# Rank rows of a token-shift tower spread by transfers, its gate by ScalarE's SiLU, and a new order of all stages

### Which function is being tuned?

```python
h = W[x] + A[x] @ B
x = layernorm(h)                                  # 512 features
delta = shift_by_one(x) - x
z = tanh((x + delta * mu_x) @ Wx1)                # 5 mixes of 32 rank rows
mus = einsum('blnr,nrd->blnd', z, Wx2)            # 5 mixes of 512
r, w, k, v, g = (x + delta * mus[i]) @ (Wr, Ww1.., Wk, Wv, Wg)
decay = exp(-exp(tanh(w) @ Ww2 + bw))
# scan over time: S = S * decay + k v, o = r (S + bonus k v), 32 heads
o = ((o - mean) * rsqrt(var + eps) * gn_w + gn_b) * (g * sigmoid(g))
h = h + o @ Wo
h = h + layernorm(h) @ binarised(w_ffn).T + bias
```

### Which lines change?

The selection matmuls, their selection matrix and ScalarE's copies of their results go. SyncE's queue now spreads z: for each of the four mixes two transfers, each of which reads 32 rows of the high or the low part and writes every row to two partitions; the gate's mix, formerly copied in one transfer, is spread in the same way. Wx2 comes with every row doubled to match. The low part of the gate's rank rows is formed on GpSimd by a subtraction in place of VectorE's fused operation. The gate g * sigmoid(g) is ScalarE's SiLU from the bank, in place of ScalarE's tanh of g/2 and VectorE's (tanh + 1) * g, for which the norm's weights had been halved. The list of stages is new as a whole, with 151 entries in place of 153; of the old list only lines with removed stages are shown.

```diff
-NC_MU, NC_U, NC_BW, NC_GW, NC_GB, NC_FB, NC_LOW = 0, 4, 6, 8, 12, 16, 20
+NC_MU, NC_U, NC_BW, NC_GW, NC_GB, NC_FB, NC_LOW, NC_ODD = 0, 4, 6, 8, 12, 16, 20, 21
...
-    ("sp_spread", 0, -16), ("pe_zr", 1, -11), ("act_c", 3, -39), ("dv_h2", 1, -35), ("dv_mus", 6, -33), ("pe_proj", 0, -11),
-    ("act_zr", 0, -38), ("gp_kv", 4, -38), ("dv_mus", 7, -33), ("sp_spread", 1, -16), ("pe_agT", 0, -10),
...
-    ("dv_gate", 1, -33), ("act_mx0", 0, -37), ("gp_sq", 0, -38), ("dv_prod", 0, -33), ("pe_red", 2, -12), ("act_f", 0, -40),
...
-    ("pe_fT", 1, -13), ("dv_zg", 0, -32), ("gp_gather", 0, -35), ("act_c", 1, -38), ("dv_prod", 2, -33), ("pe_z", 0, -10),
...
-    ("dv_mus", 3, -32), ("act_sq", 0, -39), ("dv_lora", 1, -31), ("pe_zr", 0, -10), ("dv_scan", 6, -33),
...
+    ("dv_h2", 1, -35), ("pe_yT", 0, -12), ("act_v", 0, -46), ("sp_z", 1, -20), ("gp_kv", 0, -57), ("dv_scan", 10, -34),
+    ("pe_yT", 1, -12), ("act_v", 1, -46), ("dv_scan", 11, -34), ("sp_spread", 6, -21), ("dv_mus", 6, -33),
+    ("gp_kv", 1, -57), ("pe_red", 1, -11), ("act_c", 0, -46), ("dv_mus", 7, -33), ("pe_red", 2, -11), ("dv_prod", 3, -34),
+    ("act_yT", 0, -48), ("sp_z", 2, -20), ("gp_sq", 0, -58), ("dv_mus", 8, -33), ("pe_ffn", 0, -12), ("act_yT", 1, -48),
+    ("dv_mus", 9, -33), ("sp_spread", 7, -21), ("pe_ffn", 1, -12), ("gp_kv", 2, -57), ("dv_prod", 4, -34),
+    ("act_mx0", 0, -45), ("dv_scan", 12, -34), ("pe_z", 0, -9), ("sp_spread", 8, -21), ("act_f", 0, -48),
+    ("dv_prod", 5, -34), ("gp_gather", 0, -55), ("pe_fT", 0, -12), ("dv_yl", 0, -35), ("act_f", 1, -48), ("dv_yl", 1, -35),
+    ("sp_z", 3, -20), ("pe_fT", 1, -12), ("gp_add", 0, -56), ("dv_scan", 13, -34), ("act_z", 0, -45), ("pe_red", 3, -11),
+    ("dv_scan", 14, -34), ("sp_z", 0, -20), ("act_c", 1, -46), ("dv_scan", 15, -34), ("gp_kv", 3, -57), ("pe_pg", 0, -10),
+    ("dv_prod", 6, -34), ("act_d", 0, -46), ("sp_spread", 9, -21), ("pe_pg", 1, -10), ("dv_prod", 7, -34),
+    ("gp_add", 1, -56), ("act_store", 0, -48), ("dv_ob", 0, -34), ("pe_mus", 0, -9), ("sp_spread", 10, -21),
+    ("dv_out", 0, -35), ("act_c", 2, -46), ("pe_var", 0, -11), ("gp_gate", 0, -58), ("dv_out", 1, -35), ("dv_zl", 0, -32),
+    ("act_sq", 0, -47), ("sp_spread", 11, -21), ("pe_proj", 4, -10), ("dv_ob", 1, -34), ("gp_zg", 0, -56),
+    ("act_th", 0, -46), ("pe_mus", 1, -9), ("dv_scan", 0, -33), ("sp_zg", 0, -20), ("dv_scan", 1, -33), ("pe_proj", 0, -9),
+    ("act_th", 1, -46), ("gp_kv", 4, -57), ("dv_scan", 2, -33), ("pe_mus", 2, -9), ("sp_spread", 12, -21),
+    ("act_rg", 0, -47), ("dv_scan", 3, -33), ("dv_mus", 0, -32), ("gp_add", 2, -56), ("pe_bs", 0, -10), ("act_y", 0, -47),
+    ("dv_mus", 1, -32), ("sp_spread", 13, -21), ("pe_agT", 0, -8), ("dv_scan", 4, -33), ("act_t2", 0, -45),
+    ("gp_kv", 5, -57), ("dv_scan", 5, -33), ("pe_w2", 0, -9), ("sp_spread", 14, -21), ("act_agT", 0, -44),
+    ("dv_on", 0, -34), ("pe_lora", 0, -8), ("gp_kv", 6, -57), ("dv_mus", 2, -32), ("act_bs", 0, -46),
+    ("sp_spread", 15, -21), ("dv_mus", 3, -32), ("pe_proj", 1, -9), ("act_ew", 0, -45), ("dv_ruk", 0, -33),
+    ("gp_bonus", 0, -57), ("pe_wo", 0, -11), ("sp_spread", 0, -20), ("dv_mus", 4, -32), ("act_s1", 0, -44),
+    ("dv_mus", 5, -32), ("pe_wo", 1, -11), ("gp_add", 3, -56), ("dv_agl", 0, -31), ("act_c", 3, -46), ("sp_spread", 1, -20),
+    ("pe_xT", 0, -8), ("dv_prod", 0, -33), ("act_n1", 0, -44), ("dv_lora", 0, -31), ("gp_delta", 0, -55), ("pe_xT", 1, -8),
+    ("sp_spread", 2, -20), ("dv_lora", 1, -31), ("act_k", 0, -45), ("pe_mus", 3, -9), ("dv_prod", 1, -33),
+    ("gp_kv", 7, -57), ("sp_spread", 3, -20), ("act_xT", 0, -44), ("dv_scan", 6, -33), ("pe_pv", 0, -9),
+    ("dv_scan", 7, -33), ("act_s2", 0, -47), ("pe_mus", 4, -9), ("gp_mix0", 0, -55), ("dv_prod", 2, -33),
+    ("sp_spread", 4, -20), ("dv_h2", 0, -34), ("act_xT", 1, -44), ("pe_pv", 1, -9), ("dv_scan", 8, -33), ("gp_add", 4, -56),
+    ("sp_spread", 5, -20), ("act_n2", 0, -47), ("pe_red", 0, -10), ("dv_scan", 9, -33),
...
-    ("pe_zr", 0): ["zr0"], ("pe_zr", 1): ["zr1"], ("pe_mus", 0): ["mu0a", "mu0b"], ("pe_mus", 1): ["mu1a", "mu1b"],
+    ("pe_mus", 0): ["mu0a", "mu0b"], ("pe_mus", 1): ["mu1a", "mu1b"],
...
-        z0_high = sb("z0_high", [P, TB], F32R)
-        z0_low = sb("z0_low", [P, TB], F32R)
+        z0 = sb("z0", [P, 2, TB], F32R)
+        zg = sb("zg", [P, 2, TB], F32R)
...
+        z_in = [sem(f"rank_rows_spread{m}") for m in range(4)]
...
             def copy_gate_rank(n, _):
 
-                sp.wait_ge(v_zg, n.times(1, 1))
-                sp.dma_start(zs[0:GLO, MIX_G, :].bitcast(F32), zs[GLO:P, MIX_G, :].bitcast(F32)).then_inc(zg_in, 16)
-
-            whole_run({"sp_spread": spread, "sp_zg": copy_gate_rank})
+                sp.wait_ge(p_zg, n.times(1, 1))
+                if n.off > 0:
+                    filled(sp, n + -1, "mu3b")
+                for part in range(2):
+                    sp.dma_start(zs[part * GLO:(part + 1) * GLO, MIX_G, :].bitcast(F32),
+                                 zg[GLO:GLO + RLO, part:part + 1, :].bitcast(F32).to_broadcast([RLO, 2, TB])).then_inc(zg_in, 16)
+
+            def spread_z(n, m):
+
+                if n.off > 0:
+                    filled(sp, n + -1, f"mu{MIXES.index(m)}b")
+                emptied(sp, n, "z")
+                for part in range(2):
+                    sp.dma_start(zs[part * GLO:(part + 1) * GLO, m, :].bitcast(F32),
+                                 z0[m * RLO:(m + 1) * RLO, part:part + 1, :].bitcast(F32).to_broadcast([RLO, 2, TB])).then_inc(z_in[m], 16)
+
+            whole_run({"sp_z": spread_z, "sp_spread": spread, "sp_zg": copy_gate_rank})
...
+            def split_gate_rank(n, _):
+
+                emptied(pool, n, "pw")
+                nc.gpsimd.tensor_tensor(zg[:, 1, :], t2[:, :], zg[:, 0, :].bitcast(F32), ALU.subtract)\
+                    .then_inc(p_zg, 1)
...
                 wait(pool, a_y, t.times(1, 1))
+                for i in range(2):
+                    emptied(pool, t, f"pg{i}")
                 nc.gpsimd.tensor_tensor(yT[:, :, :], yT[:, :, :], gate[:, t.off % 2, :, :], ALU.mult).then_inc(p_y, 1)
...
-            nc.scalar.mul(gn_half[:, :], vec_s[:, NC_GW:NC_GW + 2 * VT], 0.5).then_inc(c_gn, 1)
-            act.wait_ge(c_gn, 1)
-            act.wait_ge(c_k, 1)
-            nc.scalar.activation(rank_sel[:, :, :], zeros, ACT.Copy).then_inc(c_rank, 1)
-            act.wait_ge(c_rank, 1)
-            for m in range(4):
-                ins = nc.scalar.activation(rank_sel[:, 2 + 4 * m:4 + 4 * m, :], ident[:, m * RLO:(m + 1) * RLO].rearrange("p (q r) -> p q r", q=1)
-                                           .to_broadcast([P, 2, RLO]), ACT.Copy)
-            ins.then_inc(c_rank, 1)
...
             def z_tanh(n, _):
 
                 if n.off > 0:
-                    filled(act, n + -1, "zr1")
+                    for m in range(4):
+                        act.wait_ge(z_in[m], n.times(32))
                 w = filled(act, n, "z")
-                nc.scalar.activation(z0_high[:, :], w[:, 0:TB], ACT.Tanh).then_inc(a_z, 1)
+                nc.scalar.activation(z0[:, 0, :], w[:, 0:TB], ACT.Tanh).then_inc(a_z, 1)
                 act.wait_ge(a_z, n.times(2, 1))
                 nc.scalar.activation(w[:, 0:TB], w[:, 0:TB], ACT.Tanh).then_inc(a_z, 1)
-
-            def z_rows(n, i):
-                if n.off > 0:
-                    filled(act, n + -1, ("mu4b", "mu2b")[i])
-                take(n, f"zr{i}", zs[:, 2 * i:2 * i + 2, :], lambda w: w[:, :].rearrange("p (m t) -> p m t", m=2))
 
             def decay_tanh(n, _):
                 if n.off > 0:
                     filled(act, n + -1, "w2")
-                    filled(act, n + -1, "mu3b")
+                    act.wait_ge(zg_in, n.times(32))
                 take(n, "pw", t2[:, :], lambda w: w[:, 0:TB], ACT.Tanh, last=False)
-                take(n, "pw", zs[GLO:P, MIX_G, :], lambda w: w[GLO:P, 0:TB], ACT.Tanh)
+                take(n, "pw", zg[:, 0, :], lambda w: w[:, 0:TB], ACT.Tanh)
...
-            def gate_tanh(n, i):
+            def gate_silu(n, i):
                 if i == 0:
 
                     wait(act, p_y, n.times(1, -1))
-                w = filled(act, n, f"pg{i}")
-                nc.scalar.activation(gate[:, n.off % 2, 2 * i:2 * i + 2, :], w[:, :].rearrange("p (m t) -> p m t", m=2),
-                                     ACT.Tanh, scale=0.5).then_inc(a_th, 1)
+                take(n, f"pg{i}", gate[:, n.off % 2, 2 * i:2 * i + 2, :], lambda w: w[:, :].rearrange("p (m t) -> p m t", m=2), ACT.Silu)
...
-                                               bias=gn_half[:, VT + m:VT + m + 1], scale=gn_half[:, m:m + 1])
+                                               bias=vec_s[:, NC_GB + m:NC_GB + m + 1], scale=vec_s[:, NC_GW + m:NC_GW + m + 1])
...
-                for m, low in ((slice(0, MIX_G), low_w), (slice(MIX_G, MIX_G + 1), low_z)):
-                    ins = nc.vector.scalar_tensor_tensor(wx2_s[:, m, :], wx2_s[:, m, :].bitcast(F32), low[:, 0:1], wx2_in[:, m, :],
```

(99 more changed lines are left out.)

### What did one profiled run look like?

The page is one execution under the profiler, slowest core; times in us unless marked ns, Lnnn a source line. Parts: engine busy times, 40 slices in busy tenths (PEclk is TensorE's granted clock), DMA queues, the critical chain, the costliest instruction groups (busy, mean ns, idle before and its releaser), DMA issues.

```text
span 1660.6 us, 27940 instructions
## 1 busy us (share of the span) xinstructions
PE 1571.7 (95%) x9504; PEld 1217.5 (73%) x9504; DVE 1500.4 (90%) x2358; ACT 1062.1 (64%) x2121; POOL 1357.1 (82%) x722
## 2 busy tenths in 40 slices
PE   2789999999999999999999999999999999999964
PEld 1567778877777887777778777777877777787742
DVE  4389999999999999999999999999999999999981
ACT  4336666767666676766667676666767666677443
POOL 3578888988888898888889888888988888898750
PEclk9789999999999999999999999999999999999997
DMA  8244655544455464446555544555554456555430
GB/s 269 52 75 82 132 121 112 128 99 96 107 130 122 111 129 101 95 106 129 125 112 126 104 97 107 125 130 111 122 104 99 104 123 131 113 120 108 88 81 13
DMA packets 169451, 184.48 MB, mean 111 GB/s; under 512 B 19424, under 2 KB 154208, under 8 KB 169184
## 3 DMA queue, kind: packets, MB, share of 16 engines
q1 hardware_dynamic: 155488, 144.95, 43.2%
q0 software_dynamic: 5120, 20.98, 4.6%
q10 hardware_dynamic: 8704, 16.78, 2.8%
HBM read 29.53 MB, written 16.78 MB: 28 GB/s over the span
## 4 chain that ended last, share of the span: by engine, by line
PE 85%; ACT 4%; POOL 4%; DMA 2%; issue 2%; SPq 2%; DVE 1%; POOLq 0%; DVEq 0%; ACTq 0%
PE W L882 33%; PE W L1047 14%; PE W L1060 7%; PE O L1031 7%; PE R L882 6%; PE W L954 4%; PE W L968 4%; PE W L889 3%; SPq L351 2%; PE W L1069 2%; POOL kv L432 2%; PE W L1019 1%; PE W L1011 1%; DMA vB<-vT 1%; PE W L908 1%
## 5 line engine op out<-in xcount | busy, mean ns | idle before, releaser
L829 DVE TENSOR_TENSOR_SCAN state<-DK,state,kv 128x256 f32<-128x256 f32 x1024 | 688.7, 729 | 20.9 <-POOL kv L432 19.8
L432 POOL TENSOR_TENSOR kv<-vB,kT 128x1024 f32<-128x1024 f32 x256 | 604.9, 2370 | 23.8 <-DMA vB<-vT 16.5
L421 POOL TENSOR_TENSOR mx<-mx,xT 128x1024 f32<-128x1024 f32 x160 | 349.6, 2186 | 153.5 <-DVE mx L803 153.2
L839 DVE TENSOR_TENSOR state<-state,R 128x1024 f32<-128x1024 f32 x256 | 303.7, 1207 | 23.0 <-PE R L882 22.0
L1047 PE MATMUL W<-wo_s,yT 128*128 128x512 f32 x512 | 235.5, 604 | 8.0 <-POOL yT L454 8.0
L882 PE MATMUL W<-mx,wg_s 128*128 128x256 f32 x1024 | 231.9, 380 | 0.0
L882 PE MATMUL W<-mx,wv_s 128*128 128x256 f32 x1024 | 226.3, 379 | 0.1
L803 DVE TENSOR_TENSOR mx<-W,delta 128x512 f32<-128x512 f32 x320 | 209.6, 680 | 14.3 <-PE W L954 14.3
L882 PEld LDWEIGHTS W<-mx,wg_s 128*128 128x128 f32 x1024 | 195.1, 191 | 26.7
L882 PEld LDWEIGHTS W<-mx,wv_s 128*128 128x128 f32 x1024 | 192.2, 190 | 25.1 <-issue 0.3
L1047 PEld LDWEIGHTS W<-wo_s,yT 128*128 128x128 f32 x512 | 96.2, 197 | 108.5 <-issue 99.8
(11 more groups left out here) (111 smaller groups left out, 2901.9 us busy)
## 6 DMA issues: line engine op xcount, KB each, us to landing
vB<-vT SPq DMA_DIRECT2D x1024, 128.0 KB, 3.3
out_h<-h ACTq DMA_DIRECT2D x32, 512.0 KB, 5.0
zs<-zs SPq DMA_DIRECT2D x32, 64.0 KB, 1.9
state<-in_wx SPq DMA_DIRECT2D x1, 1280.0 KB, 8.4
wv_s<-in_wv SPq DMA_DIRECT2D x1, 1024.0 KB, 17.0
state<-in_w_ffn_t SPq DMA_DIRECT2D x1, 1024.0 KB, 21.9
state<-in_w_ffn SPq DMA_DIRECT2D x1, 1024.0 KB, 24.5
h<-in_tok,idx_u POOLq DMA_INDIRECT x64, 6.0
```

The costliest lines, as they stand in the source:

```text
L421: nc.gpsimd.tensor_tensor(m, m, xT[:, n.off % 2, :, 1:TB + 1], ALU.add).then_inc(p_add, 1)
L432: nc.gpsimd.tensor_tensor(kv[:, at:at + 2, :, :], vB[:, slot:slot + 2, :, :], kT[:, j.off % 2:j.off % 2 + 1, :, :].to_broadcast([P, 2, HH, ...
L829: ins = nc.vector.tensor_tensor_scan(state[:, v, hh, 1:TB + 1], d_t[:, hh, :], kv[:, v % KVRING, hh, :], state[:, v, hh, 0:1], ALU.mult, A ...
L839: nc.vector.tensor_tensor(s, s, R[:, :].rearrange("p (m a t) -> p m a t", m=1, a=HH).to_broadcast([P, 2, HH, TB]), ALU.mult)\
```

### How long did it take before?

| | before |
|---|---|
| time, median of 3 | 1663.07 us (1660.99 to 1665.45) |
| time of the profiled execution | 1662.42 us |
| its span | 1660.6 us |
| TensorE (PE) busy | 1571.7 us, 95% |
| VectorE (DVE) busy | 1500.4 us, 90% |
| GpSimd (POOL) busy | 1357.1 us, 82% |
| ScalarE (ACT) busy | 1062.1 us, 64% |
| instructions | 27940 |
| chain that ended last | PE 85%; ACT 4%; POOL 4%; DMA 2%; issue 2%; SPq 2%; DVE 1% |
| DMA | 184.48 MB, mean 111 GB/s |

### Did it help?

Run time went up by 0.76%.

| | before | after |
|---|---|---|
| time, median | 1664.08 us (6 runs) | 1675.8 us (6 runs, 1673.95 to 1679.78) |
| ratio | | 1.0076, 95% interval 1.0064 to 1.0089 |
| span of the profiled execution | 1660.6 us | 1672.2 us |
| TensorE, VectorE busy | 1571.7, 1500.4 us | 1553.0, 1449.0 us |
| GpSimd, ScalarE busy | 1357.1, 1062.1 us | 1377.8, 1078.5 us |

What follows compares the result with a forecast made beforehand. TensorE was taken to set the pace, staying about 3.5% ahead of VectorE after the change. 1663 us less 78 us of selection matmuls gave 1585 us, plus 12 us of waits 1597 us, range 1580 to 1640 us.

Steps and rivals of the forecast that it cites:

- 78 us of TensorE's work less: On TensorE, removing the selection matmuls that spread the rank rows saves 44.8 + 33.2 = 78.0 us, 2.44 us a block.
- 12 us of new waits: VectorE, GpSimd and the queue run in fixed orders, so waits add 0.3 to 0.5 us a block, 12 us.
- VectorE next, 4% behind: In the long middle, TensorE sets the pace and each matmul microsecond removed counts, until VectorE, 4% behind, takes over.
- the new path: From z through two tanh passes, VectorE's split and a 1.9 us transfer; some 9 us of TensorE's work should cover it.
- the strongest way to the other side: In the one transfer queue, rank rows or spreads come 3.5 us late a block: TensorE waits 112 us, about 1700 us; slower 0.12.
- The gate's part: VectorE loses 58.3 us of gate product and split; GpSimd gains 23 us; ScalarE has no net change, with 41 us table loads.

### Why was the prediction wrong?

The forecast was 1597 us: 78 us of TensorE's work less, 12 us of new waits. The measured time was 1675.8 us, 12 us more than before. Two terms were wrong: what the removed matmuls would give, which is the larger, and what the transfers would cost.

The 78 us were the busy time of the selection matmuls, which in fact held TensorE for 31 us, and a second limit stood so close that less than that was to be had: with the matmuls simply left out of the kernel before, it took 1657.64 us, 6.4 us less. Nor does the changed kernel get far below the time before when the transfers that replace them are left out after the first block: it took 1655.83 us, with TensorE busy 299.7 us of 300.

What made the kernel slower in place of a little faster is the other 20 us, from 1655.83 to 1675.8 us. The transfers go through SyncE's one queue, where an issue takes 0.6 to 0.7 us, and so close a loop from TensorE through VectorE's scans and its split of z, GpSimd's products, the queue and the landing back to TensorE, which is longer than a block of TensorE's work. With only the two transfers of mix v (the rank rows of the value projection) moved to ScalarE's queue, bytes unchanged, the changed kernel took 1658.12 us, 18 us less.

Of the 79 us between forecast and result, by the figures below over 32 blocks, about 47 us are the price of the matmuls, 16 us the new order on TensorE, 10 us the loop beyond the 12 us allowed for waits, and 6 us the end of the run.

- **The removed matmuls were priced by their busy time, 78.0 us.** Their mean durations, 373 and 281 ns, overlap with those of their neighbours. In the chain of waits of the kernel before, a block's second four of them follow one another in 0.12 us:

```profile
815.59 0.12 PE W L938
815.71 0.12 PE W L940
815.83 0.12 PE W L938
815.95 0.12 PE W L940
816.07 0.36 PE W L968
```

  Eight a block at 0.12 us hold TensorE for 0.96 us, 30.7 us in 32 blocks. The forecast counted 2.44 us a block. With these matmuls left out, TensorE's busy time in a block, overlaps counted once, fell by 0.91 us, from 48.26 to 47.35 us, which agrees. The Trainium skill says, on its page Perfetto Trace Analysis, under Identifying the Most-Contended Engine, that matmul busy time is not a good measure of how close a kernel is to roofline, because matmuls are pipelined. That the busy time of single matmuls does not price their removal either is what the rows here show: 78.0 us busy for 30.7 us of stream.

- **TensorE was taken for the only limit, with VectorE next, 4% behind.** With the selection matmuls left out of the kernel before, in its own order, the time fell by only 6.4 us, to 1657.64 us, and a block from 48.31 to 48.10 us. TensorE was then busy 1181 us of 1200 and VectorE 1156, so neither was full. By the chain of waits the next limit was the loop ScalarE's v, the queue of value spreads, their landing, GpSimd's products and mixes, TensorE. Busy shares don't show such a loop: SyncE has no row among the busy engines.

- **What stays on TensorE was taken to cost the same in the new order.** Where the transfers don't bind, the changed kernel needs 47.85 us a block. The kernel before without the 0.96 us of selection would need 48.31 - 0.96 = 47.35 us of TensorE, and 47.35 us is also its busy time in a block when the selection is left out. So the new order costs TensorE 0.5 us a block, half of what was gained. The chain of the changed kernel without the transfers shows where:

```profile
713.94 0.67 PE W L925 x4
714.61 1.13 PE W L990 x4
```

  Four shift matmuls take 0.67 us behind the 64-column projection and the bonus sums 1.13 us; before, they took 0.47 to 0.48 and, in most blocks, 0.87 us. The value projection, cut in two by a shift matmul, takes 7.1 us in place of 6.9. That the changes of form between neighbours cost this is argued from the pieces; no run isolated it.

- **Nine microseconds of TensorE's work were said to cover the new path.** That was worked out for the first mix, which comes in time, and with a transfer of 1.9 us. The third, mix v, is issued 7 us after the first, behind ten other issues, and in two blocks of the chain its transfer landed after 5.8 and 6.5 us; the median of all transfers of z from 300 to 1500 us is 4.2 us. This is the mechanism named as the strongest way to the other side; its size was taken as 3.5 us a block for TensorE, and the loop in fact stood 0.68 us above TensorE's work (48.53 against 47.85 us). The forecast's 12 us for all waits would have been 0.4 us a block.

- **The drain was left out.** From the last block's first matmul to the end it is 172.7 us after and 166.3 us before. The variants of the changed kernel that run at TensorE's pace (transfers of z left out, their low part left out, or mix v's on ScalarE's queue) have 170.5 to 173.2 us, the kernel before without selection 165.5 us. So it goes with the new order, and is 6.4 of the 11.6 us by which the span grew. The new order also moves this matmul against the other stages of its block; how much of the 6.4 us that accounts for was not taken apart.

The sum by block: 48.31 - 0.96 (selection) + 0.50 (order on TensorE) + 0.68 (loop through the queue) = 48.53 us. The 0.50 is what is left between the other figures, so that the sum closes proves nothing by itself.

- **The gate's part was priced nearly rightly, and nothing here shows that it mattered.** SiLU brought one table load of 1.28 us a block and GpSimd's subtraction 0.73 us, as forecast; VectorE lost 51 us where 58 were forecast, and ScalarE gained 16 us where no change was forecast. None of these engines was full. No run undid the gate's part by itself.

Two things stay open. With all parts of the change put into the order of the kernel before, it took 1789.23 us; there the transfers' places were chosen for the test, and SiLU stood between other tables, so it shows that the old order has no room for them at these places, not what their best places would give. And putting all of z first in the queue took 1705.56 us, because the value spreads, then issued behind z, came late to GpSimd: they were as urgent as z. Whether another order of this one queue would do as well as the second queue was not tried.

### What carries over to other kernels?

Price a matmul that is to go by the step it adds to the stream (0.12 us here), not by its busy time (0.28 to 0.37 us), and look for the loop that stands next behind the full engine: a run with the work simply left out costs little and showed here that only 6 us were to be had. When work moves from an engine to transfers, count the issues on the queue (here 42 a block at 0.6 to 0.7 us), find what stands ahead of each one that a full engine waits for, and give that one another queue with idle time before reordering the first. The Trainium skill, on its page Trainium Kernel Development and Optimization, under Key Constraints, says that transfers of several queues share the same engines and that issuing from several saves only the issue time. Here that was enough: with mix v's two transfers on ScalarE's queue and the bytes unchanged, ten issues no longer stood ahead of them, and the kernel took 18 us less.

### What did the runs show of the hardware?

With all parts of the change in the order of the kernel before, TensorE waited about 5 us in a block, and its granted clock fell. One block, microsecond by microsecond (columns: stretch, length, busy us of PE, PEld, DVE, ACT, POOL, clock, DMA share, GB/s):

```profile
766.00:767.00 1.00, 0.00 (x0) 0.00 (x0) 1.00 (x3) 0.00 (x0) 1.00 (x1) 1.00 0.99 226
767.00:768.00 1.00, 0.00 (x0) 0.00 (x0) 0.47 (x2) 0.00 (x0) 1.00 (x2) 0.69 0.88 189
768.00:769.00 1.00, 0.00 (x0) 0.00 (x0) 0.00 (x0) 0.00 (x0) 1.00 (x1) 0.50 0.69 154
...
773.00:774.00 1.00, 1.00 (x5) 0.87 (x5) 0.28 (x2) 0.59 (x3) 0.00 (x0) 0.50 0.00 0
774.00:775.00 1.00, 1.00 (x17) 0.43 (x16) 1.00 (x3) 0.24 (x1) 0.68 (x1) 0.89 0.00 0
```

TensorE had its last matmuls at about 764 us and the next at 769.2 us. The granted clock fell from 1.00 (2.4 GHz) to 0.50 (1.2 GHz) within the idle time and stayed there until 774 us, while TensorE was busy again. The 64-column projections at that level followed one another in 0.42 us:

```profile
769.92 0.42 PE W L937
770.35 0.42 PE W L937
```

where they take 0.21 us at a granted clock of 1.00, as in the kernel before:

```profile
816.43 0.21 PE W L968
```

This wait of about 5 us thus cost some 1.5 us more on the projection alone (seven steps of 0.21 us), an estimate from these rows. In the changed kernel itself, with waits of about 1 us a block, the clock stayed at 1.00 from 300 to 1500 us.
